# Local attention on eight cores: second softmax reordered, and x's second piece and the second key weights handled another way at the start

**Trace summary.** One profiled execution on the slowest core, in us unless ns is written; L12 is line 12 of the kernel. 1 busy time (PEld: TensorE's weight loads), 2 busy tenths in 40 slices (PEclk: granted clock), 3 DMA queues, 4 the chain that ended last, 5 costly groups with the idle time before them and its releaser, 6 DMA issues.

```text
span 86.9 us, 1573 instructions; the slowest of 8 cores (85.9 to 86.9 us)
## 1 busy us (share of the span) xinstructions
PE 81.3 (94%) x578; PEld 71.2 (82%) x578; DVE 65.0 (75%) x96; ACT 38.6 (44%) x94; POOL 59.7 (69%) x64
## 2 busy tenths in 40 slices
PE   5997799999999999999999999999999999998970
PEld 4774699999999997999997999886888856785860
DVE  2063344587659886977999999997973999999880
ACT  6422986744977170998064266312500042334000
POOL 0000399999989999439999999999950389994000
PEclk9999999999999999999999999999999999999998
DMA  2989999899989765397864000000008970000075
GB/s 26 288 146 284 285 285 336 220 283 216 274 220 381 221 249 142 109 279 188 251 226 125 6 0 0 0 8 0 4 8 129 197 142 8 0 0 0 25 281 177
DMA packets 7447, 13.07 MB, mean 150 GB/s; under 512 B 912, under 2 KB 1296, under 8 KB 7440
## 3 DMA queue, kind: packets, MB, share of 16 engines
q1 hardware_dynamic: 6912, 11.93, 47.8%
q0 software_dynamic: 528, 1.05, 7.1%
HBM read 11.93 MB, written 1.05 MB: 149 GB/s over the span
## 4 chain that ended last, share of the span: by engine, by line
PE 70%; DVE 15%; DMA 8%; issue 2%; SPq 1%; ACT 0%
PE ps_k L334 27%; PE ps_q L334 26%; DMA x_raw<-in_xT 8%; DVE wk_lo L650 5%; DVE value_terms_apart L638 5%; PE ps_o L394 4%; DVE value L645 2%; DVE x_raw L638 2%; PE ps_o L429 2%; PE ps_o L433 2%; PE ps_o L430 2%; PE ps_k L433 1%; PE ps_s L407 1%; SPq L295 1%; PE ps_s L405 1%
## 5 line engine op out<-in xcount | busy, mean ns | idle before, releaser
L760 POOL TENSOR_TENSOR wk_lo<-raw,wk_hi 128x512 fp32r<-128x512 f32 x7 | 9.1, 1298 | 10.1 <-ACT wk_hi L496 10.1
L638 DVE SCALAR_TENSOR_TENSOR value_terms_apart<-keys,key_to_value,ps_s 128x768 f32<-128x768 f32 x12 | 12.0, 1004 | 1.7 <-PE ps_s L407 1.7
L792 POOL TENSOR_TENSOR pair_value<-value_terms_apart 128x256 f32<-128x256 f32 x11 | 9.5, 863 | 4.8 <-DVE value_terms_apart L638 4.7
L619 DVE SCALAR_TENSOR_TENSOR score_terms_apart<-ps_q,biases,keys 128x768 f32<-128x768 f32 x8 | 8.1, 1014 | 4.7 <-PE ps_q L334 3.5
L520 ACT ACTIVATE keys<-ps_k,neg_cond_key 128x257 f32<-128x257 f32 (+1 forms) x16 | 7.6, 474 | 8.5 <-PE ps_k L334 8.5
L334 PE MATMUL ps_k<-x_hi,wk_hi 128*128 128x258 f32 (+1 forms) x64 | 10.8, 287 | 0.6 <-ACT x_hi L503 0.6
L334 PE MATMUL ps_q<-x_hi,wq_hi 128*128 128x256 f32 x64 | 10.8, 288 | 0.4 <-ACT wq_hi L496 0.4
L334 PE MATMUL ps_k<-x_lo,wk_hi 128*128 128x258 f32 (+1 forms) x64 | 10.9, 287 | 0.0
L334 PE MATMUL ps_k<-x_hi,wk_lo 128*128 128x258 f32 (+1 forms) x64 | 10.5, 283 | 0.2 <-DVE wk_lo L593 0.2
L334 PE MATMUL ps_q<-x_hi,wq_lo 128*128 128x256 f32 x64 | 10.5, 284 | 0.0
L334 PE MATMUL ps_q<-x_lo,wq_hi 128*128 128x256 f32 x64 | 10.4, 281 | 0.0
(11 more groups left out here) (103 smaller groups left out, 166.7 us busy)
## 6 DMA issues: line engine op xcount, KB each, us to landing
raw<-in_wk SPq DMA_DIRECT2D x8, 256.0 KB, 5.3
raw<-in_wq SPq DMA_DIRECT2D x8, 256.0 KB, 5.4
raw<-in_wv SPq DMA_DIRECT2D x8, 256.0 KB, 5.6
raw<-in_wo SPq DMA_DIRECT2D x8, 256.0 KB, 4.1
x_raw<-in_xT SPq DMA_DIRECT2D x4, 264.0 KB, 6.3
raw<-in_x SPq DMA_DIRECT2D x4, 256.0 KB, 3.8
raw<-in_bo POOLq DMA_DIRECT2D x1, 1024.0 KB, 9.9
out<-raw SPq DMA_DIRECT2D x3, 256.0 KB, 2.2
```

The source lines that it names most:

```text
L619: dve.scalar_tensor_tensor(dst, each_tap(ps_q[n % 2][:, 0:HALF]), bq[:, c:c + 1], window(c, h), ALU.add, ALU.mult).then_inc(score_term_rea ...
L638: dve.scalar_tensor_tensor(value_term[n % V_SLOTS], window(c, h), key_to_value[:, c:c + 1], alpha, ALU.add, ALU.mult).then_inc(value_term_ ...
L760: pool.tensor_tensor(w_lo[w][:, c, :], raw_slot(item), w_hi[w][:, c, :].bitcast(F32), ALU.subtract).then_inc(w_low_pool, 1)
L792: pool.tensor_tensor(pair_value[:, n % PAIRS, :], own[:, 0, :], own[:, 1, :], ALU.add).then_inc(pair_ready, 1)
```

**Old kernel.**

| what | value |
|---|---|
| time, median of 3 runs | 89.15 us (88.94 to 89.22) |
| the profiled execution, its own time | 88.63 us |
| its span on the slowest core (core 5) | 86.9 us |
| spans of the eight cores | 85.9 to 86.9 us |
| granted TensorE clock | 0.997 to 1.000 on all cores |
| busy: TensorE, VectorE, GpSimd, ScalarE | 81.3, 65.0, 59.7, 38.6 us |
| x's second piece: issue, then its first use on ScalarE | 2.11 us, 8.74 us |
| one group of four collects, chain of waits | 55.70 us, 1.44 us long |
| one group of a single collect, chain of waits | 46.38 us, 0.57 us long |
| 12 products of the queries of a chunk, chain of waits | 1.42 to 1.43 us, 0.12 us each |
| a product with the output weights starts | every 0.23 us |
| such products that start later than that | at 70.06 by 0.25 us, 70.75 by 0.15, 72.50 by 0.27 |

**Task.**

```python
q = (x @ WQ_w + WQ_b).reshape(Bx, Lx, nh, d)          # x: 4 x 1024 x 512, 16 heads of 64
k = (x @ WK_w + WK_b).reshape(Bx, Lx, nh, d)
ak = (ax @ WK_w + WK_b).reshape(Bx, 1, nh, d)         # one condition row per batch
av = (ax @ WV_w + WV_b).reshape(Bx, 1, nh, d)
pad_k = jnp.pad(k, ((0, 0), (1, 1), (0, 0), (0, 0)))
k_shift = jnp.stack([pad_k[:, t:Lx + t] for t in range(3)], axis=3)
K = jnp.concatenate([akb, k_shift], axis=3)           # akb, avb: ak, av for every token
V = jnp.concatenate([avb, k_shift], axis=3)
scores = jnp.einsum('blhd,blhjd->blhj', q, K) / jnp.sqrt(jnp.float32(d))
alphas = jax.nn.softmax(scores, axis=-1)
att = jnp.einsum('blhj,blhjd->blhd', alphas, V).reshape(Bx, Lx, nh * d)
return x + att @ WO_w + WO_b
```

**Patch.** At the start, the second key weights are requested fifth, directly behind x's second piece and ahead of the wait for its first piece. The high part of x's last chunk is made by VectorE, with a semaphore of its own, and no longer by ScalarE. The products over x's second piece take the passes with the high part of x first, for keys and queries, and then both passes with its low part.

In the second half, the collects come in two groups of three (ahead of the queries of chunk 6, and behind the first output step) and no longer in groups of one, four and one. The slots of the score terms follow. The output steps are in another order: seven and no longer nine of them come ahead of the spread. ScalarE's exponential and VectorE's softmax steps stand earlier among the value steps, and VectorE's low part of the value of chunk 5 comes ahead of its own sum of chunk 7.

```diff
@@ -63,7 +63,8 @@
 X_PIECES = (KC, 1)
-X_DONE = (0, X_PIECES[0])
+ACT_X_PIECES = sum(X_PIECES) - 1
 WARM = 10
@@ -90,6 +91,7 @@
 SECOND_COLLECTS = 1 + NC - SECOND_SUMMED
+SECOND_SLOTS = (0, 1, 2, 3, 1, 2, 0, 3)
 
@@ -197,6 +199,7 @@
         x_hi_ready = sem("x_hi_ready")
+        last_x_hi_ready = sem("last_x_hi_ready")
         x_low_ready = sem("x_low_ready")
@@ -256,8 +259,9 @@
 
-        def collected(h, c):
-            return h * FIRST_COLLECTS + max(c - summed(h) + 2, 0)
+        def score_slot(h, c):
+            return score_term[SECOND_SLOTS[c] if h else c % S_SLOTS]
 
@@ -302,10 +306,11 @@
             load_x(0, 1)
+            load(("k", 1))
 
...
             sp.dma_start(biases[:], biases_in).then_inc(small_in, 16)
-            for item in ITEMS[2:]:
+            for item in ITEMS[3:]:
                 load(item)
@@ -324,16 +329,19 @@
         def _(pe):
-            def three_passes(dst, stat, mov, before=(), ks=range(KC)):
-                for a, b in ((0, 0), (0, 1), (1, 0)):
+            PASSES = ((0, 0), (0, 1), (1, 0))
+            def three_passes(dst, stat, mov, before=(), ks=range(KC), passes=PASSES, last=(1, 0, KC - 1)):
+                for a, b in passes:
                     for k in ks:
...
                         mm = pe.matmul(dst, stat[a](k), mov[b](k), start=(a, b, k) == (0, 0, 0),
-                                       stop=(a, b, k) == (1, 0, KC - 1))
-                return mm
+                                       stop=(a, b, k) == last)
+                return mm, (a, b, k) == last
 
@@ -345,9 +353,10 @@
 
-            X_WAITS = [((0, b, k), ready, k + 1) for b, ready in enumerate((x_hi_ready, x_low_ready)) for k in range(KC)]
-            def keys_of(h, c, ks=range(KC)):
+            X_WAITS = [((0, 0, k), x_hi_ready, k + 1) for k in range(KC - 1)] + [((0, 0, KC - 1), last_x_hi_ready, 1)]
+            X_WAITS += [((0, 1, k), x_low_ready, k + 1) for k in range(KC)]
+            def keys_of(h, c, ks=range(KC), **order):
                 n = SEQ[h, c]
@@ -361,11 +370,11 @@
                 dst = ps_k[n % 2][:, 0:XCOLS if h == 0 else HALF]
-                mm = three_passes(dst, weights("k", c), tokens(h, cols), before, ks)
-                if ks[-1] == KC - 1:
+                mm, ended = three_passes(dst, weights("k", c), tokens(h, cols), before, ks, **order)
+                if ended:
                     mm.then_inc(k_done, 1)
 
-            def queries_of(h, c, ks=range(KC)):
+            def queries_of(h, c, ks=range(KC), **order):
                 n = SEQ[h, c]
@@ -374,8 +383,8 @@
                 cols = slice(1, HALF + 1) if h == 0 else slice(0, HALF)
-                mm = three_passes(ps_q[n % 2][:, 0:HALF], weights("q", c), tokens(h, cols), before, ks)
-                if ks[-1] == KC - 1:
+                mm, ended = three_passes(ps_q[n % 2][:, 0:HALF], weights("q", c), tokens(h, cols), before, ks, **order)
+                if ended:
                     mm.then_inc(q_done, 1)
@@ -388,7 +397,7 @@
                     pe.wait_ge(score_term_ready, n + 1)
-                    src = score_term[n % S_SLOTS]
+                    src = score_slot(h, c)
                 taps = TAPS + 1 if first else TAPS
@@ -442,36 +451,38 @@
             queries_of(0, 0, first)
-            keys_of(0, 0, second)
-            queries_of(0, 0, second)
+            last = (0, 1, KC - 1)
+            for passes in (PASSES[0::2], PASSES[1:2]):
+                keys_of(0, 0, second, passes=passes, last=last)
+                queries_of(0, 0, second, passes=passes, last=last)
             for c in range(1, NC):
...
                 queries_of(0, c)
-            pe.wait_ge(x_hi_ready, sum(X_PIECES))
+            pe.wait_ge(x_hi_ready, ACT_X_PIECES)
             for c in range(NC):
...
                         collect_scores(0, cc)
-                if c == 4:
-                    collect_scores(1, SECOND_SUMMED - 1)
-                if c == 7:
-                    for cc in range(SECOND_SUMMED, NC - 1):
+                if c == 6:
+                    for cc in range(SECOND_SUMMED - 1, 5):
                         collect_scores(1, cc)
...
 
-            for c in range(NC - 1):
+            for c in range(NC - 2):
                 output_of(0, c, 0)
-                if c == 1:
-                    collect_scores(1, NC - 1)
+                if c == 0:
+                    for cc in range(5, NC):
+                        collect_scores(1, cc)
             pe.wait_ge(score_term_ready, 2 * NC)
             output_of(0, 0, 1)
-            output_of(0, 1, 1)
             spread_weights(1)
-            output_of(0, NC - 1, 0)
-            for c in range(2, NC - 2):
+            for c in range(NC - 2, NC):
+                output_of(0, c, 0)
+            for c in range(1, NC - 2):
                 output_of(0, c, 1)
@@ -544,7 +555,6 @@
             x_high(0, 2)
-            x_high(0, 3)
             for _ in range(2):
@@ -571,8 +581,8 @@
             value_high(0, 5)
+            exp_of(1)
             value_high(0, 6)
-            exp_of(1)
             value_high(0, 7)
@@ -595,13 +605,16 @@
                 k = x_piece(0, n)
-                dve.wait_ge(x_hi_ready, n + 1)
+                if n == KC - 1:
+                    dve.wait_ge(last_x_hi_ready, 1)
+                else:
+                    dve.wait_ge(x_hi_ready, n + 1)
                 dve.tensor_tensor(x_lo[:, 0, k, :], x_raw[:, 0, k, 0:XCOLS], x_hi[:, 0, k, :].bitcast(F32),
...
                 n = SEQ[h, c]
-                dst = score_sum[h] if c == 0 else score_term[n % S_SLOTS][:, 0:TAPS]
+                dst = score_sum[h] if c == 0 else score_slot(h, c)[:, 0:TAPS]
                 if h == 0 and c >= S_SLOTS + 1:
@@ -610,8 +623,8 @@
 
-                    dve.wait_ge(score_sum_ready, SUMMED - 1 + min(max(c - S_SLOTS, 0), SECOND_SUMMED - 1))
-                    dve.wait_ge(scores_collected, collected(h, c - S_SLOTS) if c > S_SLOTS else FIRST_COLLECTS + (c == S_SLOTS))
+                    dve.wait_ge(scores_collected, FIRST_COLLECTS + max(c - (NC - 3), 0))
+                    dve.wait_ge(score_sum_ready, SUMMED - 1 + (SECOND_SUMMED - 1 if c > SECOND_SUMMED else 0))
                 dve.wait_ge(q_done, n + 1)
@@ -625,7 +638,7 @@
                 dst = score_term[0][:, 0:TAPS] if c == summed(h) - 1 else score_sum[h]
-                dve.tensor_tensor(dst, score_sum[h], score_term[c % S_SLOTS][:, 0:TAPS],
+                dve.tensor_tensor(dst, score_sum[h], score_slot(h, c)[:, 0:TAPS],
                                   ALU.add).then_inc(score_sum_ready, 1)
@@ -698,6 +711,8 @@
                 weight_low(next(lows))
+            dve.wait_ge(x_in[0][1], 16)
+            dve.tensor_copy(x_hi[:, 0, KC - 1, :], x_raw[:, 0, KC - 1, 0:XCOLS]).then_inc(last_x_hi_ready, 1)
             x_low(2)
@@ -730,10 +745,10 @@
             score_terms(1, 7)
+            logits_shifted(1)
             value_low(0, 5)
-            logits_shifted(1)
+            softmax_weights(1)
             value_low(0, 6)
-            softmax_weights(1)
             value_low(0, 7)
@@ -742,8 +757,9 @@
                 value_terms(1, c)
+            value_low(1, NC - 3)
             own_value(1, NC - 1)
-            for c in range(NC - 3, NC):
+            for c in range(NC - 2, NC):
                 value_low(1, c)
@@ -761,7 +777,7 @@
             def second_x_low():
-                pool.wait_ge(x_hi_ready, sum(X_PIECES))
+                pool.wait_ge(x_hi_ready, ACT_X_PIECES)
                 pool.tensor_tensor(x_lo[:, 1], x_raw[:, 1, :, 0:XCOLS], x_hi[:, 1].bitcast(F32),
```

**Outcome.** Change in run time: -1.3%.

The changed kernel takes 87.75 us (median of 6 runs) beside 88.99 us of the kernel before (6 runs, in the same rounds): 1.24 us less, and a ratio of 0.9871 with a 95% interval of 0.9831 to 0.9911. Left out of all other times and of the interval are executions in which cores of one die show a granted clock near 0.85 (94.6 to 96.4 us, whatever the kernel) and single ones of 90.0 to 90.5 us without it; one of the latter, 90.26 us, stands among these six, whose median is 87.75 us with or without it.

A forecast was written before the change was run, and what follows sets the result against it. Bounds: TensorE, dense from 9 us to the end, and behind the second softmax VectorE, whose value terms wait for the spread weights. 89.15 - 0.4 (start) - 1.1 (second softmax) = 87.65 us; predicted 87.7 us, range 87.1 to 88.5.

The forecast's parts named there:

- The start, 0.4 us: Products over x's second piece: most of about 0.45 us of TensorE waiting should go, counted as 0.4 us.
- The risk that the forecast named: Earlier-requested key weights compete with x's second piece, landing it 1.5 us later on the slowest core: 89.5 us; slower, chance 0.06.
- The last score term, "some 0.5 us earlier": Second softmax, VectorE: the last score term can start at about 58.5 us instead of 58.97.
- The spread, "64.25 us instead of 65.47": Second softmax, TensorE: with seven output steps ahead, not nine, the spread starts at about 64.25 us instead of 65.47.
- The weights, which the forecast had ready 0.5 us earlier: Second softmax, VectorE: softmax weights ready near 63.85 us instead of 64.37.
- The waits that vanish, 0.58 + 0.67 us: TensorE behind the spread: 0.58 us between 79.35 and 80.16, and 0.67 us in three gaps near 70 to 72, vanish.
- The sum, 1.1 us behind the start: Second softmax to the end: vanished waits plus 0.27 us, less a new wait of about 0.35 us, gain about 1.1 us.
- 0.27 us kept for the group of collects that is gone: Second softmax: three groups of collects become two, saving TensorE the two switches around a group, 0.27 us.
- the new wait: TensorE ahead of the second spread: a new wait for the last collect costs about 0.35 us.

The follow-up runs named there:

- the softmax part: The changed kernel with the start of the kernel before, so only the edits around the second softmax: 87.83 us, ratio 0.9906 to the kernel before.

**Why the prediction was right, and where a step of it missed.**

The forecast was 87.7 us, 1.45 us less than the 89.15 it started from; measured were 87.75 us, 1.24 us less than the 88.99 us of the same rounds. The main cause is that two output steps (2 x 0.69 us of TensorE) moved from ahead of the second spread to behind it. With that edit alone VectorE ended 0.87 us earlier, counted from the start of the last keys products of the first half, as all distances here; with all of the softmax part 1.01 us earlier; and with the softmax part but the old output order 0.74 us later than in the kernel before. In the kernel before, the weights were ready at 34.91 us and the spread started at 36.01 us, 1.1 us later, because it stood behind TensorE's own output steps; later TensorE starved for the values that the spread releases.

- *The start, 0.4 us.* The forecast took 0.45 us for two waits inside x's second piece, and this size was right: from the piece's first use to the products of the next weights the shortest distance on a core fell from 2.44 to 2.01 us. The net was less. With the second key weights requested earlier, x's second piece came 0.3 us later (8.0 to 8.1 us in three traces with the new request, 7.6 to 7.8 in five with the old one), and in the changed kernel three of the eight cores then waited for the second key or query weights. The start alone gave a ratio of 0.9971 (0.9937 to 1.0006). The first half's last keys came at 28.67 to 28.84 us from the start of the program, as a mean of the cores, in three kernels with the new start, and at 28.81 to 29.03 us in four with the old one. So the 0.4 us were not reached, and whether the start gained anything at the end is not shown. The risk that the forecast named, that the earlier request delays x's second piece, was real in kind, but 0.3 us and not 1.5. The Trainium skill, "DMA: Bandwidth & Descriptors", section "Queues, rings and completion order", says that descriptors of one ring are taken in order, and that a later one may finish writing before an earlier one. The traces agree with the first half: on every core of every trace x's second piece landed 0.3 to 2.7 us ahead of the second key weights, which were requested behind it. That a later one finishes first happened in none, and no run here shows which mechanism cost the 0.3 us.
- *The last score term, "some 0.5 us earlier": this step failed.* It did not move at all (29.51 us from the last keys of the first half, both before and after). TensorE did finish the last queries 0.96 us earlier (28.35 and not 29.31 us). The forecast knew that VectorE was busy with value terms, but still let it take up 0.5 us of this, more than the 0.33 to 0.36 us that it had waited for these queries on seven cores before; on the eighth it had not waited at all. After, it began the score term of chunk 6 at 25.75 us, counted from there, and not at 25.16, because the low part of a value ahead of it took 1.05 us and not 0.48 (and the queries of chunk 6, now behind three collects, ended at 25.47 and not 24.82 us, and would hardly have allowed it earlier). From there its queue left no slack, and it and no longer TensorE held the last term. So the last collect waited 0.89 us and not 0.35. With one low part (about 0.9 us with its wait) moved from ahead of that term to behind it, the term came 0.95 us earlier and the end 0.93 us.
- *The spread, "64.25 us instead of 65.47".* The forecast was 1.2 us earlier; it became 0.73. Six output steps stand between the last collect and the spread, and that collect stayed where it was (30.63 us before, 30.57 after), as it waited for the last score term. The weights, which the forecast had ready 0.5 us earlier, were ready at 34.90 us and not 34.91.
- *The waits that vanish, 0.58 + 0.67 us.* Both waits did vanish, but the size was too small, and they had two causes. Summed over all output products behind the spread, the starts above the pace of 0.2275 us made 1.96 us before and 0.10 us after, so 1.86 us vanished and not 1.25. Of the difference, 0.47 us are products in five places that follow 0.08 to 0.11 us late, four of them right behind a wait; the rest is spread in hundredths. The new output order took away the three waits near 70 to 72 us. With that order alone the last one stayed, 0.4 us at the product and 0.11 us at the next; it is gone where VectorE makes the low part of chunk 5 ahead of its own sum of chunk 7. TensorE before, core 5:

```profile
70.06 0.47 PE L429 MATMUL ps_k<-wo_hi,wk_hi 128*128 128x512 f32 x1
70.37 0.40 PE L430 MATMUL ps_k<-wo_lo,wk_hi 128*128 128x512 f32 x1
70.75 0.50 PE L433 MATMUL ps_k<-wo_hi,wk_lo 128*128 128x512 f32 x1
71.08 0.39 PE L429 MATMUL ps_k<-wo_hi,wk_hi 128*128 128x512 f32 x1
71.31 0.40 PE L430 MATMUL ps_k<-wo_lo,wk_hi 128*128 128x512 f32 x1
```

  From 70.06 to 70.37 and from 70.75 to 71.08 us there are 0.31 and 0.33 us, where the pace is 0.23.
- *The sum, 1.1 us behind the start.* With 0.27 us kept for the group of collects that is gone, and the two measured terms, TensorE's end is 0.27 + 1.86 - 0.89 = 1.24 us earlier, and 1.25 was seen. The program's end got only 1.01 of it: VectorE's last additions, which had waited for TensorE, now stand back to back behind its low parts and end 0.77 us behind the last product and not 0.53. The forecast had the new wait 0.54 us too small and the vanished waits 0.61 us too small, and these two misses cancelled by luck; the third, at VectorE's end, cost 0.24 us. That the total came out well does not speak for each term.

One step of VectorE shows two lengths. The low part of a value took 0.48 us on core 5 before, while GpSimd's next operation, issued beside it, took 1.03 us; on core 2 after, the same low part took 1.05 us and GpSimd's operation 0.74. The Trainium skill, "SBUF — State Buffer", section "SBUF: two separate sides", says that a VectorE operation with two SBUF inputs and a GpSimd operation that reads SBUF take a shared port pair as an exclusive lock, and that the second to come waits. The traces agree that one of the two is always long: where GpSimd's record starts up to 0.04 us behind VectorE's, VectorE's is the long one (one core before, all eight after), and where it starts 0.04 to 0.06 us behind, GpSimd's is (seven cores before). In the kernel before this decided nothing: core 2 had the long form (1.05 us), VectorE then did not wait for the last queries, and the last score term still came at 29.51 us.

**What to carry to other kernels.**

When an engine releases work for another, ask what stands ahead of the release in its own program: here the data was ready 1.1 us earlier, and two steps moved behind the release gave 0.87 us although not one instruction went away. Before counting on an earlier start on a second engine, write down that engine's queue from the last point at which it waited. If its work fills the time, an earlier input gives nothing: here the last queries came 0.96 us earlier for nothing, and one small step moved out of the way then gave 0.95 us of it. A transfer requested earlier can make one under way land later (by 0.3 us here): look at all landings, over all cores and several executions.

**What the runs showed that was not expected.**

- Behind the start, the eight cores and different executions agree to about 0.05 us in nearly all their distances (one core was 0.2 us later with the new output order alone, and one 0.8 us later with the low part moved), while the program's time varies by half a microsecond and more with the landings at the start. A distance from a mark inside the program therefore settled questions that one or two times could not.
- A wait of TensorE costs more than its idle time: the product behind the one that waited also follows 0.08 to 0.11 us late.
- Asking for the second key weights about 2 us earlier did not bring their first use forward (9.1 to 9.2 us beside 8.9 to 9.3 us).
